# Loading Q's four rows of scales of a group with one transfer, in an eight-core attention and FFN kernel

### What does this kernel compute?

```
mod = (silu(c) @ wmod).reshape(1, 6, 1, 512)       # sa ca ga sb cb gb
h = layernorm(x) * (1 + ca) + sa                    # x is 1 x 1024 x 512
w = (qw - 8) * repeat(scales, 128, axis=0)          # for q, k, v and o; qw is int32, 0 to 15
q, k = rope(h @ wq), rope(h @ wk); v = h @ wv       # 32 query heads, 8 key/value heads, 128 wide
ctx = softmax(causal(q @ k.T / sqrt(128))) @ v
x = x + ga * (ctx @ wo)
h = layernorm(x) * (1 + cb) + sb
x = x + gb * ((silu(h @ Wg.T) * (h @ Wu.T)) @ Wd.T) # M = 1792
```

### What was edited?

The four transfers of 256 KB that fill `s_q` for a group (128 partitions x 512 float32 each) become one of 1024 KB, with one semaphore in place of four. It is issued once all four products of the group before have read `s_q`, and a product of Q with any row now waits for the whole. The four transfers of the last group's output scales become one in the same way. The lists of steps of all engines and of the load queue are rewritten.

```
-TENSOR_START = ("scale0 scale1 scale2 scale3 shift H0 H1 H2 H3 K0 H4 H5 K1 H6 K2 H7 K3 V0 K4 Q0 Q1 K5 Q2 K6 Q3 K7 V1 "
+TENSOR_START = ("scale0 scale1 scale2 scale3 shift H0 H1 H2 H3 K0 H4 K1 H5 H6 H7 K2 K3 V0 K4 K5 Q0 K6 Q1 Q2 K7 Q3 V1 "
                 "V2 QT V3")
-TENSOR_PERIOD = ("K0 Q0 S0 K1 S1 Q1 Q2 K2 K3 PV S2 K4 O0 K5 O1 Q3 K6 T0 S3 K7 T1 O2 V0 O3 MOD0 T2 V1 T3 QT T4 R V2 T5 "
-                 "MOD1 V3")
+TENSOR_PERIOD = ("Q0 K0 S0 K1 K2 S1 K3 Q1 PV Q2 S2 K4 O0 T0 O1 K5 K6 S3 K7 Q3 T1 O2 O3 V0 T2 V1 V2 MOD0 V3 R QT T3 T4 "
+                 "T5 MOD1")
-VECTOR_PERIOD = ("min0 q_scale0 k_sum1 min1 q_scale1 k_sum2 k_sum3 q_scale2 ctx_low min2 o_scale0 k_sum5 o_scale1 "
-                 "k_sum6 q_scale3 turn_low0 min3 k_sum7 o_scale2 turn_low1 k_add0 q_rope o_scale3 v_low0 mod_copy0 "
-                 "turn_low2 v_low1 turn_low3 q_low turn_low4 recip k_add1 v_low2 turn_low5 mod_copy1 v_low3")
+VECTOR_PERIOD = ("q_scale0 min0 k_sum1 k_sum2 min1 q_scale1 k_sum3 q_scale2 ctx_low min2 o_scale0 o_scale1 k_sum5 "
+                 "turn_low0 k_sum6 k_sum7 q_scale3 min3 turn_low1 o_scale2 k_add0 q_rope o_scale3 v_low0 turn_low2 "
+                 "v_low1 v_low2 mod_copy0 q_low turn_low3 v_low3 turn_low4 recip turn_low5 k_add1 mod_copy1")
-SCALAR_START = ("silu root0 tokens0 h_z0 h_z1 root1 h_z2 wv_cast cast_wk k_start0 h_z3 tokens1 wv_high h_z4 h_z5 h_z6 "
+SCALAR_START = ("silu root0 cast_q0 tokens0 h_z0 h_z1 cast_wk root1 h_z2 h_z3 wv_cast tokens1 h_z4 wv_high k_start0 "
...
-POOL_PERIOD = ("wv_scale q_add1 wv_low q_add2 k_rotate0 o_add0 q_add3 o_add1 spread k_rotate1 k_low0 o_add2 o_add3 "
+POOL_PERIOD = ("wv_scale q_add1 wv_low q_add2 o_add0 k_rotate0 o_add1 q_add3 spread k_low0 k_rotate1 o_add2 o_add3 "
                "k_low1")
-SYNC_START = ("wmod0 c x0 wmod1 wmod2 q_tables wmod3 s_k x1 masks ident sq0 wk sq1 int3 wv int0 sq2 int1 next_wk "
-              "k_tables int2 sq3 int6 swap0 next_sq0 next_sq1 so0 int5 int7 next_sq2 swap1 int4 so1 next_wv next_sq3")
-SYNC_PERIOD = "wk mod0 sq0 int7 int4 swap0 so2 int1 so3 int0 sq1 mod1 sq2 swap1 int2 int3 int5 wv so0 int6 so1 sq3"
+SYNC_START = ("int3 x0 wmod0 c wmod1 wmod2 ident wmod3 x1 s_k masks q_tables wk wv int2 int0 k_tables int1 int4 sq3 "
+              "swap0 next_wv int7 next_wk so0 int5 int6 swap1 next_sq3 so1")
+SYNC_PERIOD = "mod0 swap0 int7 int1 wk int2 so2 so3 mod1 swap1 int4 sq3 so0 so1 int0 int5 int6 int3 wv"
...
-POOL_LAST = "o_add0 o_add1 so_gate0 so_gate1 spread so_gate2 o_add2 o_add3 base so_gate3 last_o_add"
-SYNC_LAST = "last_so raw0 x_own int3 int2 so2 so3 mod2 mod3 int0 raw1 raw2 raw3 raw4 int1 raw5 raw6"
+POOL_LAST = "o_add0 o_add1 so_gate0 spread so_gate1 so_gate2 so_gate3 o_add2 o_add3 base last_o_add"
+SYNC_LAST = "last_so so2 x_own raw0 so3 raw1 int0 mod2 mod3 raw2 int3 raw3 raw4 raw5 int1 raw6 int2"
...
-            def load_sq(g, kt):
+            def load_sq(g):
                 if g:
-                    sp.wait_ge(q_scaled, KT * (g - 1) + kt + 1)
-                sp.dma_start(s_q[:, kt, :], sq_dram[g, kt].partition_broadcast(P)).then_inc(sq_loaded[kt], 16)
+                    sp.wait_ge(q_scaled, KT * g)
+                sp.dma_start(s_q[:, :, :].rearrange("p t n -> p (t n)"), sq_dram[g].rearrange("t n -> (t n)").partition_broadcast(P))\
+                    .then_inc(sq_loaded, 16)
...
                 sp.wait_ge(q_scaled, KT * NKV)
-                for h in range(HPG):
-                    sp.dma_start(s_q[:, h, :], so_dram[NKV - 1, h].partition_broadcast(P)).then_inc(last_so_loaded, 16)
+                sp.dma_start(s_q[:, :, :].rearrange("p h n -> p (h n)"), so_dram[NKV - 1].rearrange("h n -> (h n)").partition_broadcast(P))\
+                    .then_inc(last_so_loaded, 16)
...
-                dve.wait_ge(sq_loaded[kt], 16 * (g + 1))
+                dve.wait_ge(sq_loaded, 16 * (g + 1))
```

More of the change, by code:

```diff
@@ L73 @@
-VECTOR_PERIOD = ("min0 q_scale0 k_sum1 min1 q_scale1 k_sum2 k_sum3 q_scale2 ctx_low min2 o_scale0 k_sum5 o_scale1 "
-                 "k_sum6 q_scale3 turn_low0 min3 k_sum7 o_scale2 turn_low1 k_add0 q_rope o_scale3 v_low0 mod_copy0 "
-                 "turn_low2 v_low1 turn_low3 q_low turn_low4 recip k_add1 v_low2 turn_low5 mod_copy1 v_low3")
-SCALAR_START = ("silu root0 tokens0 h_z0 h_z1 root1 h_z2 wv_cast cast_wk k_start0 h_z3 tokens1 wv_high h_z4 h_z5 h_z6 "
-                "cast_q0 cast_q1 cast_q2 cast_q3 h_z7 v_high0 k_start1 hq_high v_high1 next_q0 next_wk next_q1 next_q2 "
-                "v_high2 q_high next_q3 k_high0 k_high1 v_high3")
@@ L79 @@
[L79 to L83, removed]
-POOL_PERIOD = ("wv_scale q_add1 wv_low q_add2 k_rotate0 o_add0 q_add3 o_add1 spread k_rotate1 k_low0 o_add2 o_add3 "
-               "k_low1")
@@ L86 @@
-SYNC_START = ("wmod0 c x0 wmod1 wmod2 q_tables wmod3 s_k x1 masks ident sq0 wk sq1 int3 wv int0 sq2 int1 next_wk "
-              "k_tables int2 sq3 int6 swap0 next_sq0 next_sq1 so0 int5 int7 next_sq2 swap1 int4 so1 next_wv next_sq3")
-SYNC_PERIOD = "wk mod0 sq0 int7 int4 swap0 so2 int1 so3 int0 sq1 mod1 sq2 swap1 int2 int3 int5 wv so0 int6 so1 sq3"
-TENSOR_LAST = ("S0 PV S1 S2 O0 O1 T0 T1 S3 T2 T3 O2 T4 T5 O3 R last_PV last_O0 last_O1 last_O2 last_O3 MOD2 MOD3 HT "
-               "GU0 GU1 GU2 MT0 MT1 GU3 DN0 MT2 GU4 DN1 MT3 DN2 GU5 MT4 GU6 MT5 DN3 DN4 MT6 DN5 DN6")
@@ L92 @@
-VECTOR_LAST = ("min0 gate0 min1 ctx_low min2 gate1 gate2 o_scale0 gate3 o_scale1 min3 turn_low0 turn_low1 turn_low2 "
[6 rows of a table removed]
-SCALAR_LAST = ("cast_o0 cast_o1 cast_o2 exp0 ctx_high cast_o3 exp1 exp2 turn_high0 last_cast_o0 last_cast_o1 "
[3 rows of a table removed]
-POOL_LAST = "o_add0 o_add1 so_gate0 so_gate1 spread so_gate2 o_add2 o_add3 base so_gate3 last_o_add"
-SYNC_LAST = "last_so raw0 x_own int3 int2 so2 so3 mod2 mod3 int0 raw1 raw2 raw3 raw4 int1 raw5 raw6"
+TENSOR_PERIOD = ("Q0 K0 S0 K1 K2 S1 K3 Q1 PV Q2 S2 K4 O0 T0 O1 K5 K6 S3 K7 Q3 T1 O2 O3 V0 T2 V1 V2 MOD0 V3 R QT T3 T4 "
+                 "T5 MOD1")
@@ new lines @@
+VECTOR_START = ("sums0 weigh0 root0 weigh1 bias0 weigh2 tokens0 weigh3 mod sums1 h_high0 root1 bias1 h_high1 tokens1 "
+                "h_low1 h_high2 h_high3 k_sum1 h_low3 h_high4 h_high5 k_sum2 k_sum3 h_high6 h_high7 h_low5 h_low7 "
+                "hq_low v_low0 k_sum5 q_scale0 q_scale1 k_sum6 q_scale2 k_add0 k_sum7 q_scale3 q_rope picks q_low "
+                "v_low1 v_low2 k_add1 v_low3")
+VECTOR_PERIOD = ("q_scale0 min0 k_sum1 k_sum2 min1 q_scale1 k_sum3 q_scale2 ctx_low min2 o_scale0 o_scale1 k_sum5 "
+                 "turn_low0 k_sum6 k_sum7 q_scale3 min3 turn_low1 o_scale2 k_add0 q_rope o_scale3 v_low0 turn_low2 "
+                 "v_low1 v_low2 mod_copy0 q_low turn_low3 v_low3 turn_low4 recip turn_low5 k_add1 mod_copy1")
@@ new lines @@
+SCALAR_START = ("silu root0 cast_q0 tokens0 h_z0 h_z1 cast_wk root1 h_z2 h_z3 wv_cast tokens1 h_z4 wv_high k_start0 "
+                "cast_q1 h_z5 h_z6 cast_q2 h_z7 hq_high v_high0 cast_q3 k_start1 next_q0 next_wk next_q1 v_high1 "
+                "next_q2 k_high0 q_high next_q3 v_high2 v_high3 k_high1")
+SCALAR_PERIOD = ("k_start0 wv_cast exp0 cast_o0 cast_o1 exp1 cast_o2 wv_high cast_o3 ctx_high k_start1 exp2 turn_high0 "
+                 "turn_high1 cast_q0 cast_q1 cast_wk cast_q2 exp3 k_high0 v_high0 turn_high2 v_high1 q_high turn_high3 "
+                 "turn_high4 v_high2 cast_q3 turn_high5 k_high1 v_high3")
@@ new lines @@
+POOL_START = ("ones h_low0 wv_scale h_low2 wv_low zero_hi h_low4 h_low6 k_rotate0 zero_acc q_add1 q_add2 zero_lo "
+              "q_add3 k_low0 k_rotate1 k_low1")
+POOL_PERIOD = ("wv_scale q_add1 wv_low q_add2 o_add0 k_rotate0 o_add1 q_add3 spread k_low0 k_rotate1 o_add2 o_add3 "
+               "k_low1")
+SYNC_START = ("int3 x0 wmod0 c wmod1 wmod2 ident wmod3 x1 s_k masks q_tables wk wv int2 int0 k_tables int1 int4 sq3 "
+              "swap0 next_wv int7 next_wk so0 int5 int6 swap1 next_sq3 so1")
@@ new lines @@
+SYNC_PERIOD = "mod0 swap0 int7 int1 wk int2 so2 so3 mod1 swap1 int4 sq3 so0 so1 int0 int5 int6 int3 wv"
+TENSOR_LAST = ("S0 PV S1 S2 T0 O0 O1 T1 S3 T2 O2 T3 T4 T5 O3 R last_PV last_O0 last_O1 last_O2 last_O3 MOD2 MOD3 HT "
+               "GU0 GU1 GU2 MT0 GU3 MT1 MT2 DN0 DN1 GU4 MT3 DN2 GU5 GU6 MT4 DN3 MT5 DN4 MT6 DN5 DN6")
+VECTOR_LAST = ("min0 gate0 gate1 gate2 min1 ctx_low min2 o_scale0 o_scale1 gate3 turn_low0 min3 turn_low1 turn_low2 "
[6 rows of a table added]
+SCALAR_LAST = ("cast_o0 cast_o1 cast_o2 cast_o3 exp0 ctx_high exp1 exp2 last_cast_o0 turn_high0 last_cast_o1 "
[3 rows of a table added]
@@ L269, in build @@
         wk_loaded, wv_loaded, sv_loaded = sem("wk_loaded"), sem("wv_loaded"), sem("sv_loaded")
-        sq_loaded = [sem(f"sq_loaded{n}") for n in range(KT)]
+        sq_loaded = sem("sq_loaded")
         so_loaded = [sem(f"so_loaded{n}") for n in range(2)]
@@ L443, in _ @@
                 elif step in ("sq", "next_sq"):
-                    load_sq(0 if step == "sq" else 1, n)
+                    load_sq(0 if step == "sq" else 1)
                 elif step == "so":
```

(4 more changed lines are left out.)

### What does the profiler show before the change?

How to read it: one execution, slowest core, us unless ns; L and a number is a source line. 1 busy time by engine, 2 the same in 40 slices (tenths; PEclk the granted TensorE clock), 3 DMA queues, 4 the chain that set the end, 5 groups by cost and what they waited for, 6 DMA issues and landing times.

```text
span 317.6 us, 4596 instructions; the slowest of 8 cores (300.4 to 317.6 us)
## 1 busy us (share of the span) xinstructions
PE 262.2 (83%) x1422; PEld 213.6 (67%) x1422; DVE 235.9 (74%) x388; ACT 159.2 (50%) x300; POOL 171.1 (54%) x135
## 2 busy tenths in 40 slices
PE   2491869499599979996998998999799894787994
PEld 2480759378588958885887887889685473643873
DVE  0675599288976986996699699798879664369484
ACT  3045722487454746664475666467444454052640
POOL 0005554488626469939467995874963823760000
PEclk9997699879879999997999999999999997699999
DMA  7996617837843984499597559659737068994000
GB/s 199 294 272 211 223 33 215 273 102 206 225 142 111 222 264 133 97 268 286 113 256 242 134 157 281 167 161 278 245 87 247 3 202 261 316 419 194 1 0 35
DMA packets 29513, 60.14 MB, mean 189 GB/s; under 512 B 3504, under 2 KB 4016, under 8 KB 29488
## 3 DMA queue, kind: packets, MB, share of 16 engines
q1 hardware_dynamic: 29488, 59.83, 63.7%
HBM read 55.36 MB, written 0.26 MB: 175 GB/s over the span
## 4 chain that ended last, share of the span: by engine, by line
PE 46%; DMA 12%; issue 12%; DVE 11%; POOL 9%; SPq 5%; ACT 3%; DVEq 0%; POOLq 0%; ACTq 0%
PE ps L1224 4%; PE ps L1225 4%; DMA wv_int<-in_wv 4%; PE ps L1248 4%; PE ps L1311 3%; PE ps L1249 3%; DMA s_o<-in_so 3%; DMA k_swap<-k_raw 3%; PE ps L1298 3%; PE ps L1330 3%; DMA w_int<-in_wq 2%; PE ps L1332 2%; PE ps L1331 2%; PE ps L1299 2%; PE ps L1300 2%
## 5 line engine op out<-in xcount | busy, mean ns | idle before, releaser
L514 POOL TENSOR_TENSOR k_swap<-k_swap,sinT 128x512 f32<-128x512 f32 x16 | 21.0, 1310 | 46.3 <-DMA k_swap<-k_raw 46.3
L535 POOL TENSOR_TENSOR acc<-acc,o_scaled 128x512 f32<-128x512 f32 x28 | 39.3, 1403 | 10.9 <-DVE o_scaled L905 9.9
L825 DVE SCALAR_TENSOR_TENSOR k_raw<-ps,s_k,k_raw 128x512 f32<-128x512 f32 x48 | 35.7, 744 | 6.1 <-PE ps L1249 5.0
L1276 PE MATMUL ps<-wv_hi,hT_hi 128*128 128x256 f32 x128 | 37.0, 289 | 0.0
L1278 PE MATMUL ps<-wv_hi,hT_lo 128*128 128x256 f32 x128 | 36.2, 283 | 0.0
L1277 PE MATMUL ps<-wv_lo,hT_hi 128*128 128x256 f32 x128 | 36.2, 283 | 0.0
L1248 PE MATMUL ps<-hT_hi,wk 128*128 128x512 f32 x64 | 29.7, 464 | 5.6 <-ACT wk L628 4.4
L680 ACT CAST pT_hi<-ps 128x512 fp32r<-128x512 f32 (+1 forms) x48 | 24.7, 517 | 16.9 <-PE ps L1311 16.8
L1311 PE MATMUL ps<-ident,probs 128*128 128x128 f32 x160 | 27.3, 291 | 3.8 <-DVE o_scaled L905 3.0
L1298 PE MATMUL ps<-kT_hi,pT_hi 128*128 128x512 f32 (+1 forms) x48 | 19.2, 400 | 13.1 <-issue 9.5
L880 DVE TENSOR_REDUCE neg_max<-ps 128x1 f32<-128x256 f32 (+3 forms) x32 | 26.1, 815 | 4.4 <-PE ps L1302 4.4
(11 more groups left out here) (146 smaller groups left out, 728.5 us busy)
## 6 DMA issues: line engine op xcount, KB each, us to landing
s_q<-in_sq SPq DMA_DIRECT2D x32, 256.0 KB, 6.8
w_int<-in_wq SPq DMA_DIRECT2D x32, 256.0 KB, 5.8
w_int<-in_wo SPq DMA_DIRECT2D x32, 256.0 KB, 5.6
s_o<-in_so SPq DMA_DIRECT2D x28, 256.0 KB, 5.7
k_swap<-k_raw SPq DMA_DIRECT2D x32, 128.0 KB, 3.8
raw_in_h<-in_ffn SPq DMA_DIRECT2D x5, 768.0 KB, 15.2
wmod<-in_wmod SPq DMA_DIRECT2D x4, 512.0 KB, 10.4
x_all<-in_x SPq DMA_DIRECT2D x2, 1024.0 KB, 10.8
```

Of the source, the lines that this page charges most:

```text
L535: pool.tensor_tensor(acc[:, :], acc[:, :], o_scaled[:, n % 2, :], ALU.add).then_inc(o_added, 1)
L825: dve.scalar_tensor_tensor(out=k_raw[:, b, :], in0=bank(("K", g, n)), scalar=s_k[:, g, kt:kt + 1], in1=k_raw[:, b, :], op0=ALU.mult, op1=A ...
L1276: pe.matmul(to, hT_hi[:, kt, t], wv_hi[:, kt, :], start=(kt == 0), stop=False)
```

### How long did it take before?

| | us |
|---|---|
| median of 2 runs | 317.83 (315.6 and 320.06) |
| profiled execution, its own time | 319.45 |
| its span, slowest core | 317.6 (cores 300.4 to 317.6) |
| TensorE matmul busy | 262.2 (83%) |
| VectorE busy | 235.9 (74%) |
| GpSimd busy | 171.1 (54%) |
| ScalarE busy | 159.2 (50%) |
| period of group 5 (172 to 198), TensorE busy in it | 24.63 of 26.00 |
| chain that ended last | TensorE 46%, DMA 12%, issue 12%, VectorE 11%, GpSimd 9% |

### Did it help?

Run time went down by 4.4%.

The changed kernel takes 304.58 us (median of 11 runs) against 318.5 us (median of 10 runs of the kernel before): ratio 0.9561, 95% interval 0.9521 to 0.9602, faster by 4.4%. The forecast was 313 us, range 305 to 321. The profiled execution took 304.03 us. Times are medians over all runs of a kernel; a ratio and its interval use only its fast runs (no die longer at a lower granted clock, none over 1.5% above its fastest), and the spans of cores given with the experiments leave out only runs with a die at a lower clock, so a ratio and a difference of medians need not agree. The metric is the slowest core, so the first view of both kernels is that of the cores; its columns are the span and the mean granted TensorE clock.

The account below looks back on a forecast made before the run. TensorE was taken to bound the periods, while the start and last stage wait for data. Terms: 317.8 - 2 (start) - 0 (periods) - 3 (last stage) = 312.8, say 313 us, range 305 to 321.

Parts of the forecast that it names:

- The path through the start: Start: TensorE idled 4.38 us for the cast of wk, behind that of wv; casting wk first gains 2 us.
- The reason given in the start, scales asked for ahead of wk and wv: Start: three of four s_q rows were asked for before or among the wk and wv loads; now wk and wv lead.
- The last stage's term: Last stage: one output-scale load asked for earlier, fourth gating out of GpSimd's chain; may free 5 us, gain 3.
- The periods give 0: Seven periods: TensorE bounds them, busy 24.63 of 26.00 us in group 5's; the joined s_q should just fit; 0 us.
- K's swaps as mostly slack: Periods: a big transfer may delay K's swaps, GpSimd's largest wait (46.3 us in 13 waits), but that was mostly slack.
- The rival, scales landing too late in each period: Periods: s_q lands late, 1.5 us in each of seven, about 323.5 us; slower by over 2% had chance 0.14.
- The 10.8 us that the forecast used as a bound: Periods: a 1024 KB transfer took 10.8 us at the busy start, against some 12 to 15 us left for s_q.

Follow-up runs that it names:

- a reordered queue in the periods: The kernel before, with the s_q rows asked for just ahead of K's two swaps in the periods moved just behind them: 314.39 us against 318.33, ratio 0.9958.

### Why was the prediction wrong: the direction held, the size did not?

The forecast was a gain of 5 us (2 in the start, none in the periods, 3 in the last stage), to 313 us; the kernel gained 14 (318.5 to 304.58 us). The main cause is the new order of the work at the two ends. With the new lists of the start and of the last stage, the periods as they were and every transfer still of 256 KB, the kernel took 309.68 us against 318.08: 8.4 us by the medians, 5 to 8.4 by the ratio (0.9787, interval 0.9735 to 0.9839), so about half of the 14 or more. The rest, 5 us by the medians, is the new lists of the periods (2.5, 307.2 with all lists) and the joined transfer (up to 2.6 more); the intervals tell neither of the two alone from nothing, but they do tell the sum (0.9735 to 0.9839 without both, 0.9521 to 0.9602 with both). Two steps of the forecast failed: the 2 us for the start were too few, and the 0 for the periods and the joined transfer together was not 0 for the slowest core.

- **The path through the start was right, its term too small.** It said that the first product of K stood behind the cast of wk, which stood behind that of wv, and took 2 us of a wait of 4.38. The product did come 2.3 us earlier (27.93 to 25.64). But the sum stopped there. K's other products also moved ahead of Q's, so the second swap of K's halves went out earlier: on core 5 at 46.00 us in place of 49.05. GpSimd had waited 4.3 to 8.3 us for it on all eight cores, on the slowest inside the chain that ended last, and does not wait for it now. The mark behind the first group's last exponentials, GpSimd's `sums_spread` (it runs once per group), came 5.2 us earlier on the median core (77.0 to 71.8). The new lists of the start alone brought 318.08 to 313.69 us, 4.4 where 2 had stood, by five runs. That this swap is what gave the part above 2 is read from the traces; no run moved it alone.
- **The reason given in the start, scales asked for ahead of wk and wv, does not carry it.** The load queue's new order for the start with the old work took 318.16 us against 318.84 (ratio 1.0012, 0.9927 to 1.0097), though the first product of K came 1.8 us earlier. The queue then waited 18 us at an integer tile that ScalarE had not made room for; the scales behind it were asked for at 35.92 and the first swap of K's halves right behind them. GpSimd waited 4.6 to 6.7 us for that swap (1.0 to 1.8 before), its sums of Q came later, and TensorE waited 2.9 to 5.5 us for Q on every core. The lists of the engines and of the queue gain together.
- **The last stage's term was of the right size, and its reason is not borne out.** The forecast took 3 us, from asking for one row of output scales earlier and moving a gating out of the chain. The last stage's lists alone brought 2.9 us by the medians (315.18 against 318.08; ratio 0.9925, 0.987 to 0.998), and from the seventh spread (that of the seventh of the eight groups) to x, the end of the attention, the median core gained 3.2 us in the changed kernel (40.2 to 37.0). But with that one load ahead of the FFN's first chunk, and GpSimd's spread ahead of the gatings, the kernel gained nothing: 320.6 us against 318.08, ratio 1.0028; the fourth head then waited 5.10 us for its scales. So the agreement of the 3 is partly luck, and which of the other moves gives it is open. The slowest core gained more, 7.6 us from the seventh spread to x (44.3 to 36.7), since it had been worse off than the others. Its profile had the pieces: GpSimd waited 6.26 us for K's last swap, VectorE 3.14 us ahead of the second head's scaling, and the spread began 4.2 us after its exponentials, behind two gatings that had themselves waited for the last group's scales until 269.75. I followed one piece of the chain, the 10.40 us transfer, and not the ones ahead of it.
- **"The periods give 0" held for the median core, and together with the joined transfer not for the time.** The forecast read one core, the slowest, and one of its good periods (26.00 us, TensorE busy 24.63). Before, the distance from spread to spread went from 23.3 to 31.2 us over cores and groups. On top of the new ends the new period lists do not shorten the median core (301.3 to 300.9 us) but the slowest goes from 308.6 to 304.9, by four runs each. On the kernel before, alone, they took the time from 318.33 to 316.36 us and drew the cores together from 298 to 316 us to 302.4 to 315.0, at the cost of the fastest. The step that failed is the reading of one core's profile for a metric that is a maximum over eight.
- **K's swaps as mostly slack: right in the periods, not in the start.** GpSimd's wait for them fell from 46.3 to 4.1 us, and it looked like the cause. But with the second swap of each period put back behind the 1024 KB transfer the wait was 20.6 to 22.6 us again on every core, and the kernel took 305.74 us; and with both ends new and the old periods it was still 30.2 to 44.1 us while most of the gain was there. In the start the traces speak for waits that count: the second swap's stood in the chain, and the first swap's, made longer, went with a gain that did not come. The earlier landing comes with the new lists, not with the joined transfer: 3.8 us (median) before, 2.4 with the new lists and 256 KB transfers, 2.3 with the joined one, and 4.4 with the swap behind the 1024 KB. The Trainium skill (DMA: Bandwidth & Descriptors, "Queues, rings and completion order") states that on each DMA engine the descriptors are consumed in ring order. From that a small transfer issued behind large ones waits for them, and these numbers agree.
- **The rival, scales landing too late in each period, did not come.** 1024 KB landed in 6.6 us (median) and VectorE never waited for them. The 10.8 us that the forecast used as a bound is that of another transfer of this size, x, in the crowded start.
- **The joined transfer itself** was given nothing in the forecast, and the runs leave it between 0 and 2.6 us. The Trainium skill (DMA: Bandwidth & Descriptors, "Specifications") gives 512 B as the least transfer for the full rate; the rows of 2 KB were above it before. By that rule, joining them changes little, and the runs do not contradict it.

### What carries over to other kernels?

Where the metric is the slowest of several cores, cut the spans of all cores at marks that stand for the same place in the work, before a forecast: the median tells what a stage costs, the spread between cores what evening it out can give. A large wait in the profile is not a cost until it is put back alone: 17 us of waits came back here for about 1 us, which the intervals do not tell from nothing. When lists of steps are rewritten for several engines at once, take the ends of the program and the load queue's order apart as experiments; here the load queue's new order for the start without the engines' (ratio 1.0012), two moves in the last stage (1.0028) and a reordered queue in the periods (0.9958) brought nothing that the intervals tell from nothing.

### What did the runs show that I had not expected?

- A transfer of 1024 KB in the periods landed in 6.6 us (median), where each of four of 256 KB had taken 6.8 with others around it. In the median the size hardly counts, which suggests that most of the time to landing is that of the queue in front; the least times do differ, 3.3 us for 256 KB and 5.6 for 1024 KB (core 3 of each kernel).
- The same program on eight cores with the same work spread by 18 us (298 to 316 us, mean fastest and slowest of the kernel before), and the order of the steps alone, with the same transfers, halved that (295.9 to 304.9).
- Four transfers of 256 KB asked for just ahead of a swap of 128 KB made GpSimd wait 4.6 to 6.7 us for it in place of 1.0 to 1.8, and that undid a start whose first product of K came 1.8 us earlier.
